# Self attentions whose score and value bursts are mixed with chunks of dense products, with loop ends and a rank chain put in another order

### Which function is being tuned?

```python
# layer 0, mixer: low-rank decay attention
qk = h_norm @ concatenate((u, v), axis=1)          # R = 16 each
q, k = l2norm(qk[..., :R]), l2norm(qk[..., R:])
A = einsum('bir,bjr,rij->bij', q * alpha, k, gamma[:, None, None] ** diff * mask)
out = (gate * causal_conv(h_norm, kernel) + einsum('bij,bjd->bid', A, h_norm)) @ proj_w.T + proj_b
# layer 0, third part: self attention, 16 heads of 32, then a mixture of 8 experts
scores = einsum('bhqd,bhkd->bhqk', q, k) / sqrt(dk)
o = einsum('bhqk,bhkd->bhqd', softmax(scores), v)
x = x + o.reshape(B, S, D) @ Wo
# layer 1, first part: cross attention, 16 heads, 257 keys
out = einsum('bhst,bhtd->bhsd', softmax(where(mask, q @ k.T / sqrt(dk), -1e9)), v) @ wo_w.T + wo_b
# layer 1, second part: causal self attention with a second score term
scores = Q @ K.T / scale + lambda_attn * einsum('bhid,hde->bhie', tanh(Q), J_attn) @ tanh(K).T
out = softmax(where(causal, -inf, scores)) @ V @ Wo.T + bo
# layer 1, third part: shared expert (gate, up, down) and 8 routed experts
```

### What does the change do?

In both self attentions a dense product no longer stands as one block between the bursts. After each quarter of a burst (32 matmuls, or 64 for the scores of layer 1) TensorE does one chunk (three matmuls) of a dense product: `self_scores` and `self_values` call `beside(hb)` after each quarter. The scores of tile t are mixed with the output projection of tile t - 2 (in layer 1, for the first two tiles, with the value projection of t + 1), the values of t - 1 with the value projection of a later tile, or at the loop's end with a column of the next feed-forward part. The scores of layer 1, which were halved around a dense product, and its value projection, which was halved around the values, are quartered too. Three orders change beside that. In the rank chain the value product of the last tile comes after the rank products of the first group, and transposes and rank products of the second group alternate; a weight split on ACT and DVE (`next_after("0.wv")`) comes later, and GpSimd takes the last tile's norm after the first group's rank norms. In the last round of the layer 1 cross attention the second half of the value projection comes after that round's scores and the previous round's output. In the layer 1 self attention DVE empties the scores of t before the dense product beside them, and one gate column at the end of the loop moves.

```diff
@@ -1102,22 +1099,19 @@
             pe.wait_ge(setup_ready, 1)
             values_out(T - 2)
             transpose_h(0)
-            values_out(T - 1)
             transpose_h(1)
             for t in range(2, TG):
                 transpose_h(t)
                 rank_products(t - 2)
             for t in range(TG - 2, TG):
                 rank_products(t)
-            for t in range(TG, T - 2):
+            values_out(T - 1)
+            rank_keys(0)
+            transpose_h(TG)
+            rank_mix(0)
+            for t in range(TG + 1, T):
                 transpose_h(t)
-            rank_products(TG)
-            rank_keys(0)
-            transpose_h(T - 2)
-            rank_products(T - 3)
-            transpose_h(T - 1)
-            rank_mix(0)
-            rank_products(T - 2)
+                rank_products(t - 1)
             rank_products(T - 1)
             rank_apply(0)
@@ -1144,14 +1138,30 @@
                         mlp_out(t)
 
 
-            def self_scores(name, t, pairs, midway=None):
+            def token_chunk(key, w, src, t, c):
+
+                if c == 0:
+                    wait_banks(key)
+                mm = split_product(banks(key), cut(src, slice(None), c, tok(t)), cut(w, slice(None), c, slice(None)), c == 0, c == C - 1)
+                if c == C - 1:
+                    mm.then_inc(ready, 1)
+
+            def feature_chunk(name, w, src, g, m, c):
+
+                key = name + (g, m)
+                if c == 0:
+                    wait_banks(key)
+                mm = split_product(banks(key), cut(w, slice(None), c, slice(m * P, (m + 1) * P)), cut(src, slice(None), c, grp(g)),
+                                   c == 0, c == C - 1)
+                if c == C - 1:
+                    mm.then_inc(ready, 1)
+
+            def self_scores(name, t, pairs, beside=None):
 
 
                 wait_banks((name, t))
                 bk = banks((name, t), 4)
                 for hb in range(C):
-                    if hb == C // 2 and midway is not None:
-                        midway()
                     for hl in range(HG):
                         hs = slice(hl * DK, (hl + 1) * DK)
                         for j in range(PB):
@@ -1161,9 +1171,12 @@
                                 a_ = a[hs, hb, ts] if len(a.shape) == 3 else a[hs, hb, t, js]
                                 mm = nc.tensor.matmul(bk[js, hl, hb * SEQ:(hb + 1) * SEQ], a_, k[hs, hb, ts],
                                                       start=(i == 0), stop=(i == len(pairs) - 1))
-                mm.then_inc(ready, 1)
-
-            def self_values(name, t, V, PTs):
+                    if hb == C - 1:
+                        mm.then_inc(ready, 1)
+                    if beside is not None:
+                        beside(hb)
+
+            def self_values(name, t, V, PTs, beside=None):
 
 
                 wait_banks((name, t))
@@ -1187,31 +1203,40 @@
             def hidden(m):
                 feature_major(("h2", 0), wait_unit("2.w1.0"), T1, 0, [m])
 
-            def attention_out(t):
-                wo3 = wait_unit("2.o")
-                wait(("o3", t))
-                token_major(("x3", t), wo3, T1, t)
+            def attention_out(t, c):
+                if c == 0:
+                    wait_unit("2.o")
+                    wait(("o3", t))
+                token_chunk(("x3", t), (high_w(UNIT["2.o"]), low_w(UNIT["2.o"])), T1, t, c)
+
+            def hidden_chunk(m, c):
+                if (m, c) == (0, 0):
+                    wait(("t6", TG - 1))
+                    wait_unit("2.w1.0")
+                feature_chunk(("h2", 0), (high_w(UNIT["2.w1.0"]), low_w(UNIT["2.w1.0"])), T1, 0, m, c)
 
             for t in range(T + 1):
                 if t < T:
-                    self_scores("s3", t, [(A0, A1)])
-                if t >= 2:
-                    attention_out(t - 2)
+                    self_scores("s3", t, [(A0, A1)], None if t < 2 else lambda c: attention_out(t - 2, c))
+                else:
+                    for c in range(C):
+                        attention_out(t - 2, c)
                 for v in values_at(t):
                     token_major(("v3", v), wv3, T1, v)
                 if t >= 1:
                     pe.wait_ge(prob_ready, prob["s3", t - 1])
                     wait(("v3", t - 1))
-                    self_values("o3", t - 1, A2t, SCP[:, 2 + (t - 1) % 2, :])
-                for v in values_after(t):
-                    token_major(("v3", v), wv3, T1, v)
-                if t >= T - 1:
-                    if t == T - 1:
-                        wait(("t6", TG - 1))
-                    hidden(t - T + 1)
+                    if t >= T - 1:
+                        beside = lambda c: hidden_chunk(t - T + 1, c)
+                    elif t >= 2:
+                        beside = lambda c: token_chunk(("v3", t + 1), wv3, T1, t + 1, c)
+                    else:
+                        beside = None
+                    self_values("o3", t - 1, A2t, SCP[:, 2 + (t - 1) % 2, :], beside)
                 if t >= 3:
                     transpose_tile("t6", t - 3, xn, XNB["t6"])
-            attention_out(T - 1)
+            for c in range(C):
+                attention_out(T - 1, c)
             for t in range(T - 2, T):
                 transpose_tile("t6", t, xn, XNB["t6"])
                 hidden(t - T + 4)
@@ -1297,8 +1322,9 @@
                     for hb in range(C):
                         mm = nc.tensor.transpose(bk[:, hb * BATCH:(hb + 1) * BATCH], VL[0:BATCH, hb * P:(hb + 1) * P], ident[0:BATCH, 0:BATCH])
                     mm.then_inc(ready, 1)
+                if b < BATCH - 1:
+                    context_values(b, ct, 1)
                 if b < BATCH:
-                    context_values(b, ct, 1)
                     wait(("k4", b))
                     wait_banks(("s4", b))
                     bk = banks(("s4", b), 4)
@@ -1322,6 +1348,7 @@
                                 mm = nc.tensor.matmul(out_, Vb[v % 2][:, k, hs], PT4[v % 2][:, k, ps], start=(k == 0), stop=(k == KT - 1))
                     mm.then_inc(ready, 1)
                 if b == BATCH - 1:
+                    context_values(b, ct, 1)
                     u = UNIT["3.o"]
                     pe.wait_ge(w_full[raw_slot(u)], 16 * fills(u))
                     wait(("vlt",))
...
+            def output(t, c):
+
+                if c == 0:
+                    wait_unit("4.o")
+                    wait(("o5", t))
+                token_chunk(("x5", t), (high_w(UNIT["4.o"]), low_w(UNIT["4.o"])), T1, t, c)
+
+            def gate(m, c):
+                if (m, c) == (0, 0):
+                    wait(("t8", TG - 1))
+                    wait_unit("5.gate")
+                feature_chunk(("sg",), (high_w(UNIT["5.gate"]), low_w(UNIT["5.gate"])), T1, 0, m, c)
 
             normed = lambda t: H[:, t, :]
             for t in range(T + 1):
                 if t < T:
-                    between = (lambda: values_whole(t + 1)) if t < 2 else (lambda: output(t - 2))
-                    self_scores("s5", t, [(A0, A1), (QJ, A3)], between)
+                    self_scores("s5", t, [(A0, A1), (QJ, A3)],
+                                (lambda c: token_chunk(("v5", t + 1), w, T1, t + 1, c)) if t < 2 else lambda c: output(t - 2, c))
                 else:
-                    output(t - 2)
-                    gate(2)
-                if 1 <= t < T - 2:
-                    values_part(t + 2, range(0, C // 2))
+                    for c in range(C):
+                        output(t - 2, c)
                 if t >= 1:
                     pe.wait_ge(prob_ready, prob["s5", t - 1])
                     wait(("v5", t - 1))
-                    self_values("o5", t - 1, A2t, SCP[:, 2 + (t - 1) % 2, :])
-                if 1 <= t < T - 2:
-                    values_part(t + 2, range(C // 2, C))
-                if T - 2 <= t < T:
-                    if t == T - 2:
-                        wait(("t8", TG - 1))
-                    gate(t - T + 2)
+                    self_values("o5", t - 1, A2t, SCP[:, 2 + (t - 1) % 2, :],
+                                (lambda c: token_chunk(("v5", t + 2), w, T1, t + 2, c)) if t < T - 2 else lambda c: gate(t - T + 2, c))
                 if t >= 2:
                     transpose_tile("t8", t - 2, normed, XNB["t8"])
-            output(T - 1)
-            gate(3)
+            for c in range(C):
+                output(T - 1, c)
+            for c in range(C):
+                gate(3, c)
             transpose_tile("t8", T - 1, normed, XNB["t8"])
@@ -2210,23 +2219,22 @@
                                              bc(con_("lower").unsqueeze(1), P, TG, P), ALU.mult))
                 nc.vector.tensor_tensor(AT[:, tg(g), :], AT[:, tg(g), :], bc(convm.unsqueeze(1), P, TG, P), ALU.add).then_inc(dve_drained, 1)
 
-            norm("n2", "t2", X, 0)
+            for t in range(TG):
+                norm("n2", "t2", X, t)
             value_drain(T - 2)
-            for t in range(1, TG):
```

(95 more changed lines are left out.)

### What did one profiled run look like?

One profiled execution on the slowest core, in us unless ns is written; L12 is line 12 of the kernel. 1 busy time (PEld: TensorE's weight loads), 2 busy tenths in 40 slices (PEclk: granted clock), 3 DMA queues, 4 the chain that ended last, 5 costly groups with the idle time before them and its releaser, 6 DMA issues.

```text
span 1672.9 us, 35527 instructions
## 1 busy us (share of the span) xinstructions
PE 1580.6 (94%) x15730; PEld 1273.3 (76%) x15730; DVE 936.7 (56%) x1402; ACT 624.7 (37%) x1073; POOL 196.6 (12%) x169
## 2 busy tenths in 40 slices
PE   6978999999999999999999999999989998999996
PEld 3734688888777788877888888888858776778884
DVE  5323475335456575582655556565553366468886
ACT  2211343234434312122333344433424412348882
POOL 1300142000000000022000000000003000084331
PEclk9989899999999999999999999999989988999998
DMA  6297301111010111102222222211110100079995
GB/s 226 97 342 295 120 1 57 51 51 57 26 53 4 52 51 51 51 26 90 58 58 58 58 58 58 58 39 39 39 58 26 58 4 29 9 299 392 413 407 205
DMA packets 59640, 172.37 MB, mean 103 GB/s; under 512 B 6256, under 2 KB 23168, under 8 KB 48992
## 3 DMA queue, kind: packets, MB, share of 16 engines
q1 hardware_dynamic: 52512, 153.80, 25.4%
q0 software_dynamic: 3664, 10.27, 1.6%
q10 hardware_dynamic: 3312, 6.03, 1.0%
HBM read 151.69 MB, written 18.39 MB: 102 GB/s over the span
## 4 chain that ended last, share of the span: by engine, by line
PE 86%; DVE 6%; issue 4%; ACT 2%; POOL 1%; DMA 1%; SPq 0%; DVEq 0%; ACTq 0%; POOLq 0%
PE PS L874 24%; PE PS L876 23%; PE PS L875 23%; PE PS L1162 2%; PE PS L1291 2%; PE PS L1015 2%; PE PS L1322 1%; PE PS L1308 1%; PE PS L889 1%; PE PS L1447 1%; PE PS L1036 1%; PE PS L1176 1%; DVE X L2625 1%; PE PS L1098 1%; POOL H L1898 1%
## 5 line engine op out<-in xcount | busy, mean ns | idle before, releaser
L874 PE MATMUL PS<-T1h,Wh 128*128 128x512 f32 x480 | 191.9, 400 | 4.2 <-issue 4.2
L1890 POOL TENSOR_TENSOR rs<-ve,half 128x1 f32<-128x1 f32 (+1 forms) x64 | 44.7, 699 | 1268.2 <-DVE ve L1979 983.5
L876 PE MATMUL PS<-T1h,Wl 128*128 128x512 f32 x480 | 190.3, 396 | 0.0
L875 PE MATMUL PS<-T1l,Wh 128*128 128x512 f32 x480 | 190.1, 396 | 0.0
L2041 DVE TENSOR_TENSOR Wl<-W,Wh 128x2048 fp32r<-128x2048 f32 x40 | 92.5, 2316 | 110.2 <-ACT Wh L1506 110.0
L874 PE MATMUL PS<-CTh,Wh 128*128 128x256 f32 x512 | 148.8, 291 | 2.4 <-ACT SCP L1754 2.4
L875 PE MATMUL PS<-CTl,Wh 128*128 128x256 f32 x512 | 145.4, 284 | 0.0
L876 PE MATMUL PS<-CTh,Wl 128*128 128x256 f32 x512 | 145.3, 284 | 0.0
L874 PE MATMUL PS<-Wh,B1h 128*128 128x512 f32 x340 | 135.0, 397 | 0.0
L876 PE MATMUL PS<-Wh,B1l 128*128 128x512 f32 x340 | 132.6, 390 | 0.0
L875 PE MATMUL PS<-Wl,B1h 128*128 128x512 f32 x340 | 132.5, 390 | 0.0
(11 more groups left out here) (357 smaller groups left out, 3418.0 us busy)
## 6 DMA issues: line engine op xcount, KB each, us to landing
W<-units_dram SPq DMA_DIRECT2D x54, 1024.0 KB, 5.0
pool_area<-units_dram SPq DMA_DIRECT2D x19, 1024.0 KB, 7.8
pool_area<-ctx_t_dram SPq DMA_DIRECT2D x32, 512.0 KB, 4.2
T1f<-ctx_dram SPq DMA_DIRECT2D x25, 512.0 KB, 7.1
SCP<-units_dram SPq DMA_DIRECT2D x9, 1024.0 KB, 8.1
H<-ctx_t_dram SPq DMA_DIRECT2D x15, 516.0 KB, 9.1
T1f<-ctx_t_dram SPq DMA_DIRECT2D x12, 516.0 KB, 7.4
xs_dram<-pool_area SPq DMA_DIRECT2D x23, 256.0 KB, 4.3
```

The lines of the kernel that those rows point to most:

```text
L874: nc.tensor.matmul(out_, a[0], b[0], start=first, stop=False)
L875: nc.tensor.matmul(out_, a[0], b[1], start=False, stop=False)
L876: return nc.tensor.matmul(out_, a[1], b[0], start=False, stop=last)
L1890: nc.gpsimd.tensor_tensor(rs[:, t, 0:n], ve[:, t, 0:n], half[:, 0:n], ALU.pow).then_inc(power_ready, 1)
```

### How long did it take before?

| | |
|---|---|
| time, median of 3 runs | 1672.93 us (1671.13 to 1674.79) |
| the profiled execution's own time | 1674.75 us |
| its span in the trace | 1672.9 us |
| TensorE (PE) busy | 1580.6 us, 94% |
| its weight loads (PEld) busy | 1273.3 us, 76% |
| DVE busy | 936.7 us, 56% |
| ACT busy | 624.7 us, 37% |
| mean granted TensorE clock | 0.967 of full speed |

### What did the forecast say?

TensorE was taken to bound both self attentions, losing time to idling and a lowered clock. Terms -12 -15 +16 +6 -3 -3 -2 -3 = -16 us gave 1657 us, range 1637 to 1675.

### Faster or slower?

The kernel needs nearly the same time, 0.45% more.

The changed kernel takes 1678.58 us (median of 20 runs) against 1672.58 us (20 runs) of the kernel before: ratio 1.0045, 95% interval 1.003 to 1.006. By this ratio, which is not the quotient of the two medians (they differ by 6.0 us), it is slower by about 7.5 us; a gain of 16 us was forecast. The profiled execution took 1680.96 us, its span 1679.1 us, the mean granted clock is 0.973.

The account below looks back on a forecast made before the run.

Parts of the forecast that it names:

- where the shared banks make TensorE wait: Both self attentions: drains showing at each scores-to-values turn cost 6 us in all, old waits on drains shrink by 3.
- the turn from scores to values: Banks shared by scores and values: with one chunk (0.69 us) between, 0.3 to 0.5 us of drain shows each time, +6 us.
- the old waits for banks: Both self attentions: old waits on drains, about 7 us of TensorE's idle time, shrink by 3 us.
- the clock: Both self attentions: evened load brings back about two thirds of the clock loss, about 15 us.
- the price of shape changes: Both loops: dense to small and back costs 0.20 us a pair; five or six more pairs a tile, 16 us together.
- the issue waits: Both self attentions: waits after bursts of small products, put down to instruction issue, mostly go, about 12 us.
- the end of the cross attention: Context attention's end: value product behind the scores, last softmax about 2.9 us earlier, 5.3 us wait shrinks as much; -3 us.
- the rank chain: Rank chain: its reordering gives 1 to 2 us, entered in the sum as -2.
- the loop ends: Ends of the self attention loops: about 3 us of gain.

### Why was the prediction wrong?

The main cause of the slower kernel is the mixing in the layer 0 self attention: with TensorE's loop there put back as it was, and everything else as changed, the kernel took 0.9928 of the time before instead of 1.0045, 19.6 us less. The other parts together gained about 12 us. The forecast was a gain of 16 us.

**The failed step: where the shared banks make TensorE wait.** Scores and values take turns in banks 0 to 3. The prediction put 6 us on the turn from scores to values, where only one chunk now stands between, and let the old waits for banks shrink by 3 us. Over both self attentions these waits went from 6.3 to 10.9 us in the traces, so that the sum of +3 us was near, but by luck: in the changed kernel no wait for banks is listed at that turn, and the waits at the other turn, from the values to the next scores, grew instead, in layer 0 from 2.9 to 9.6 us. The prediction looked at the drain that stands next to a burst and not at what stands ahead of a drain on its engine. In layer 0 DVE's order for a tile is softmax of tile t, the residual and statistics of t - 2, and then the second part (the low halves) of the values of t - 1, whose banks the scores of t + 1 need. So the last score of a tile starts a chain of about 8 us (in one tile of the trace from 537.5 to 545.6 us) that must end before the next scores start. As one burst the scores took 1.2 us, and the values and dense products behind them, some 7.6 us at the full clock, covered the chain but for two waits of 1.7 and 1.2 us. In quarters the scores take 3.8 us at the full clock, the loop becomes 3.8 + 8.1 = 11.9 us, and TensorE's own work of about 10 us no longer covers it; where the clock had fallen they took 5.1 us, and the loop 13.3 us.

The runs bear this out. Leaving the scores whole and only the values mixed brought 14.9 of the 19.6 us back, with 3.6 us of these waits left. With TensorE's order untouched and only DVE's second half of softmax moved behind the low halves, the waits fell to 2.9 us, the loop from 120.4 to 107.0 us, and the kernel by about 11 us. The same move in the kernel before gave 6 us, so that timing alone would credit only about half of it to the mixing, and that half is not clear of noise; where the control gains its 6 us is not shown. The Trainium skill, "TensorE: Matmul & The Clock Gate", section "Architectural detail: the array is 16× 32×32, not 1× 128×128", says that ACT and DVE take their queues strictly in order. This trace agrees: in the same tile the low halves began at 544.9 us, behind all of the softmax and 1.7 us after ACT had left them ready.

**The term that missed by most: the clock.** The prediction had two thirds of the loss at the low clock, 15 us, come back since the load is more even. By the granted clock of the stretches, with its two levels of 2.4 and 1.2 GHz, the time at the lower one rose in layer 0 from 16 us (0.92 of 102 us) to 34 us (0.86 of 120.3 us), and in layer 1 it fell from 31 to 14 us: nothing in sum. Each low stretch seen in layer 0 stands behind one of TensorE's waits, and with DVE's order moved and those waits short the loop had 0.95, 11 us at the lower level. The granted clock of all runs agrees with the traced ones. Over the whole program the median granted clock was 0.971 before (45 runs on two chips), 0.975 in the changed kernel (20 runs), and 0.981 with TensorE's layer 0 loop put back (6 runs) as with only DVE's order moved (10 runs). This last move took an estimated 21 us off the time at the lower level (95% interval 13 to 28 us, from the clock and span of each run), worth up to 10 us, where 11 were gained; in the kernel before the same move took off 6 us (-1 to 13). So the longer loop cost twice, by its waits and by the slower clock behind them. That the even mix alone lifts the clock is not seen in layer 0.

**Right: the price of shape changes.** 0.20 us was forecast for a pair of changes, from dense to small matmuls and back. A quarter of the values with its chunk takes 1.17 us in the changed kernel (541.20 to 542.37), against 3 x 0.23 + 32 x 0.0095 = 1.00 us at the pace of whole blocks: 0.17 us a pair, some 7 us for 39 more pairs in layer 0. The Trainium skill, "TensorEngine Tiling (Array Packing)", section "Key Properties", states that a change of tiling mode drains the engine, without a price; the trace agrees with such a cost. It is most of what mixed bursts lose in layer 0 even with the short loop, 107.0 us against 98.1; another 2.1 us are a longer wait for a weight split. In layer 0 the terms are then 6.7 us more of waits, up to 9 us of clock and 7 us of shape changes, about 22 us against 18.4 measured; the stretches at low clock also hold idle time, so they overlap.

**Half right: the issue waits.** These are waits that end with nothing that the profile shows; 12 us of them were to go. In the two loops they went from 15.0 to 8.4 us. Some were no matter of instruction supply at all: the 2.2 us in layer 0 before ended 0.1 us after DVE had split a weight, as the 3.7 us did after, and mixing did not shorten that one. In layer 1, where they fell from 10.2 to 3.7 us, the mixing alone gained 8.7 us (4.5 to 13 us by the interval); how it gains them is not shown, as the trace of that run has the loop only 0.5 us shorter.

**Right in kind, too small: the end of the cross attention.** 3 us were forecast for the value product moved behind the last scores. The 5.3 us wait fell to 0.6 us, and the clock of that stretch went from 0.85 to 1.00; the stretch lost 7.4 us. The two orders alone, this one and the rank chain, took 5.6 us off the kernel. For the rank chain 1 to 2 us were forecast and none is seen. The 3 us of the loop ends were not measured by themselves.

So the sum failed on one stage: without the layer 0 mixing the kernel is 12 us faster than before (0.9928), with it 7.5 us slower.

### What carries over to other kernels?

Before a burst is spread out, follow its last instruction through every in-order queue to whatever lets the next burst start: a burst that ends early may be what hides a softmax. If that loop, burst plus chain, comes near the time of a tile, shorten the chain first (here two blocks of DVE code swapped) or leave the burst whole. Price a new wait at more than its length: here 6.7 us of waits came with up to 9 us of slower clock. And read what an "issue" wait ends with: one that ends with a weight split or a drain is not cured by thinning out instructions.

### What did the runs show of the hardware?

In layer 0, going from 128 x 128 to 32 x 32 matmuls and back costs TensorE 0.17 to 0.20 us beyond the pace of either, in bursts of 32 as in bursts of 128. There 128 packed 32 x 32 matmuls take 1.22 us, 9.5 ns each, at the full clock. In layer 1, where two score terms are summed, a burst of 128 takes 1.39 us and one of 64 takes 0.78 us, so that quartering costs more there than the changes of shape. After a wait of 1.9 us the granted clock was seen to fall to its lower level: the dense matmuls behind the wait at 530.5 to 532.4 us run 0.43 us apart, against 0.24 us ahead of it. Not every such wait did this: behind those that ended at 482.8 us (1.7 us) and 520.5 us (1.9 us) the scores ran on at the full clock.
